# A loop over groups written out as straight-line code, its waits turned from register values into constants

### What does this kernel compute?

```python
scale = (wmax - wmin) / (qmax - qmin)
deq = (clip(round(weight / scale + zero_point), qmin, qmax) - zero_point) * scale
h = layernorm(deq[ids] + BASE_PE) * gamma + beta
q, k, v = (split_heads(layernorm(h) @ W.T + b) for W, b in ((Wq, bq), (Wk, bk), (Wv, bv)))
attn = softmax(where(mask, q @ k.T / 4, -10000)) + 1e-9
h = h + (attn @ v) @ Wo.T + bo
x = layernorm(h)
topk_w, topk_idx = top_k(softmax(x @ router_w), 6)
f_all = [(silu(x @ w_gate[e]) * (x @ w_up[e])) @ w_down[e] for e in range(8)]
y = sum of f_all[topk_idx] * topk_w + shared expert (256 wide)
out = h + y
```

### What was edited?

The loop in `bodies` goes, with its unroll factor. A Python loop writes out the steps for all groups on every engine. The group number is then a Python integer, so each `wait_ge` has a constant, and the addresses of the output store and of the token-id column are constants too. The order of the instructions on each engine stays. The two loops that read the table at the start stay loops.

```diff
-UNROLL = 4
...
             step(3, 2, 1, 0)
-            for a in range(3, 3 + (groups - 5) % UNROLL):
+            for a in range(3, groups - 2):
                 step(a + 1, a, a - 1, a - 2)
-            with eng.Fori(0, (groups - 5) // UNROLL) as r:
-                for k in range(UNROLL):
-                    a = r * UNROLL + (3 + (groups - 5) % UNROLL + k)
-                    step(a + 1, a, a - 1, a - 2)
             step(groups - 1, groups - 2, groups - 3, groups - 4)
```

### What did one profiled run look like?

How to read it: one execution, slowest core, us unless ns; L and a number is a source line. 1 busy time by engine, 2 the same in 40 slices (tenths; PEclk the granted TensorE clock), 3 DMA queues, 4 the chain that set the end, 5 groups by cost and what they waited for, 6 DMA issues and landing times.

```text
span 3342.6 us, 79374 instructions
## 1 busy us (share of the span) xinstructions
PE 3011.4 (90%) x25346; PEld 2639.6 (79%) x25346; DVE 2562.7 (77%) x5949; ACT 1792.1 (54%) x6982; POOL 1448.6 (43%) x1938
## 2 busy tenths in 40 slices
PE   0008999999999999999999999999999999999998
PEld 0006888888888888888888888888888888888887
DVE  8986777777777777777777777777777777777774
ACT  1005565556555555555556555555555555555653
POOL 3002454444444444444445444544444444444533
PEclk9998999999999999999999999999999999999999
DMA  8641111111111111111111110111111111110110
GB/s 299 241 153 26 22 22 27 24 23 21 27 24 24 21 27 24 23 22 27 24 22 22 27 24 21 24 27 24 24 21 27 24 23 22 25 26 20 24 21 10
DMA packets 115652, 130.11 MB, mean 39 GB/s; under 512 B 13404, under 2 KB 103660, under 8 KB 115204
## 3 DMA queue, kind: packets, MB, share of 16 engines
q1 hardware_dynamic: 99488, 101.84, 13.3%
q0 software_dynamic: 6144, 16.79, 1.7%
q10 hardware_dynamic: 9572, 5.91, 0.7%
HBM read 74.15 MB, written 16.78 MB: 27 GB/s over the span
## 4 chain that ended last, share of the span: by engine, by line
PE 89%; issue 1%; ACT 1%; DVE 1%; POOL 0%; SPq 0%; DMA 0%; POOLq 0%; DVEq 0%
PE b_g L851 11%; PE b_g L853 9%; PE b_g L852 9%; PE b_pt L884 7%; PE b_s L852 5%; PE b_s L851 5%; PE b_s L853 5%; PE b_y L851 5%; PE b_y L852 5%; PE b_y L853 4%; PE b_ct L900 4%; PE b_s L870 4%; PE b_m L1020 3%; PE b_m L851 2%; PE b_ct L1001 1%
## 5 line engine op out<-in xcount | busy, mean ns | idle before, releaser
L449 ACT ACTIVATE early<-b_s,nm 128x128 f32<-128x128 f32 x2048 | 725.6, 367 | 358.1 <-DVE nm L641 348.0
L371 POOL TENSOR_TENSOR hh_lo<-late,hh_hi 128x256 fp32r<-128x256 f32 x640 | 473.4, 740 | 716.0 <-ACT hh_hi L462 709.6
L851 PE MATMUL b_g<-z2T_hi,gu_w_hi 128*128 128x256 f32 x2560 | 773.9, 302 | 0.0
L853 PE MATMUL b_g<-z2T_hi,gu_w_lo 128*128 128x256 f32 x2560 | 718.1, 281 | 0.0
L852 PE MATMUL b_g<-z2T_lo,gu_w_hi 128*128 128x256 f32 x2560 | 716.0, 280 | 0.0
L367 POOL TENSOR_TENSOR late<-late 128x256 f32<-128x256 f32 x512 | 392.0, 766 | 653.6 <-ACT late L529 332.5
L685 DVE SCALAR_TENSOR_TENSOR late<-late,b_g 128x256 f32<-128x256 f32 x640 | 268.5, 420 | 411.6 <-ACT late L537 409.6
L851 PEld LDWEIGHTS b_g<-z2T_hi,gu_w_hi 128*128 128x128 f32 x2560 | 486.2, 190 | 75.6 <-issue 58.4
L852 PEld LDWEIGHTS b_g<-z2T_lo,gu_w_hi 128*128 128x128 f32 x2560 | 486.1, 190 | 0.0
L853 PEld LDWEIGHTS b_g<-z2T_hi,gu_w_lo 128*128 128x128 f32 x2560 | 484.4, 189 | 0.0
L449 ACT ACTIVATION_READ_ACCUMULATOR early<-b_s,nm 128x1 f32 x2048 | 416.2, 203 | 0.0
(11 more groups left out here) (152 smaller groups left out, 7188.2 us busy)
## 6 DMA issues: line engine op xcount, KB each, us to landing
early<-in_table SPq DMA_DIRECT2D x58, 866.5 KB, 4.2
kbd<-early SPq DMA_DIRECT2D x512, 64.0 KB, 2.5
out<-late SPq DMA_DIRECT2D x64, 256.0 KB, 2.1
late<-in_table,gi POOLq DMA_INDIRECT x128, 2.8
late<-in_down ACTq DMA_DIRECT2D x1, 1024.0 KB
late<-in_gate ACTq DMA_DIRECT2D x2, 512.0 KB
late<-in_up ACTq DMA_DIRECT2D x2, 512.0 KB
late<-in_wq ACTq DMA_DIRECT2D x1, 256.0 KB
```

The source lines that it names most:

```text
L371: pool.tensor_tensor(hh[1][:, u % HBUF, :], hw[:, u % 2, :], hh[0][:, u % HBUF, :].bitcast(F32), ALU.subtract).then_inc(h_lo, 1)
L449: act.activation(pr[:, q % PRS, j, :], b_s[q % 2][:, SEQ * j:SEQ * j + SEQ], ACT.Exp, bias=nm[:, q, j:j + 1], accum_out=sm[:, s, hd:hd + 1 ...
L851: pe.matmul(dst, lhs[0], rhs[0], start=start, stop=False, **kw)
L853: return pe.matmul(dst, lhs[1], rhs[0], start=False, stop=stop, **kw)
```

### How long did it take before?

| what | value |
|---|---|
| median of three runs | 3343.74 us (3343.53 to 3345.06) |
| the profiled execution's own time | 3344.4 us |
| its span, first to last instruction | 3342.6 us |
| PE busy | 3011.4 us (90%) |
| VectorE busy | 2562.7 us (77%) |
| ScalarE busy | 1792.1 us (54%) |
| GpSimd busy | 1448.6 us (43%) |
| PE's share of the chain that ended last | 89% |
| mean granted clock of PE | 0.992 |

### What was predicted before the run?

The prediction took PE to bound the loop: 13 jumps at 3.0 us each (2.0 us gap, 1.0 us slower clock) make 39 us, so 3343.7 - 39 = 3305 us, range 3301 to 3318.

### Did it help?

The edit saved 1.2% of the run time.

The written-out kernel takes 3304.57 us (median of four, 3302.79 to 3306.04) against 3343.66 us before (median of four): ratio 0.9882, 95% interval 0.9865 to 0.9899, 39.1 us saved. The profiled execution took 3306.04 us, with a span of 3304.2 us against 3342.6 us.

The account below looks back on a forecast made before the run.

Parts of the forecast that it names:

- Register waits cost nothing, and constants alone gain almost nothing: Groups ahead of and in the loop: four written out take 188.12 us, the first looped pass 188.27 us.
- A jump costs 191.23 - 188.2 = 3.0 us: Main loop: 191.23 us per pass with its jump, 188.2 us without; 13 jumps cost 39 us.
- the gaps alone: Weaker case at the loop's jumps: only the 25.9 us of PE gaps go, the clock still falls; 3318 us.
- 2.0 us are gap and 1.0 us slower clock: PE at each jump back: 2.0 us idle in issue, then matmuls at a lower granted clock, 1.0 us.
- The rival: Written-out code is fetched no faster than run: 3.0 us at each of 56 groups, 3473 us; chance of slower 0.04.
- PE sets the time: In the loop, PE's instructions are 89% of the chain that ended last, and the other engines wait for it.

### Why was the prediction right?

The main cause of the 39.1 us: the change took away 13 jumps back to a loop start, at each of which PE stood still for 2.0 us until instructions were fetched again, and lost 1.0 us more at a lower clock. What shows it: with the loop and its register waits kept but only one jump left, the kernel took 3302.79 us, against 3304.57 us written out; and with 58 jumps in a pass so short that no instruction was fetched again, it took 3307.13 us (one execution). In the kernel before, each of the 13 gaps ends 1.6 to 1.9 us after a packet of PE's instruction queue is in.

- Register waits cost nothing, and constants alone gain almost nothing: right. It was read from four groups ahead of the loop (188.12 us) and the first pass in it (188.27 us); the written-out kernel takes 188.14 us there, and the loop cut into two passes of 28 groups has register waits on the same 56 groups and takes 3302.79 us.
- A jump costs 191.23 - 188.2 = 3.0 us, 13 of them 39 us, so 3305 us: right to 0.5 us. The pass length carried the sum because it holds everything a jump does; the gaps alone would have given 3318 us.
- Of the 3.0 us, 2.0 us are gap and 1.0 us slower clock: right as means, 25.9 / 13 = 2.0 and 12.8 / 13 = 1.0. But the clock did not fall each time. After eight of the thirteen gaps it was granted at 0.50 (1.2 GHz) for some microseconds, after five it stayed at 1.00; passes with the fall took about 1.6 us longer (192.17 against 190.52 us).
- The rival, that written-out code stalls on its own fetch at every group, 3473 us: did not come. PE has no idle time in issue, and 45 successive groups take 47.07 us each, though 134 packets of PE's instruction queue arrive between 900 and 2900 us.
- PE sets the time, and the other engines wait for it: right for the kernel as it stood, but only half of the story. With PE written out and the other four engines looping the kernel still took 3334.93 us, since VectorE then stood still for 2.7 us and ScalarE for 1.8 us at each of their own jumps, ahead of work that PE soon needs. With only PE looping it took 3342.58 us. Had the change been made on PE alone, as the argument would have allowed, it would have gained 9 us and not 39. The 3305 us came out because the change was made on every engine, which the argument had not asked for; to that extent it was luck.
- Left out of the prediction: that 3.0 us is no property of a jump. It cost about 0.04 us, which is within the noise, with one step a pass, 3.2 us with two, 7.0 us with three and 3.0 us with four. The prediction needed only the last of these, read off this kernel. With three steps PE went on only after a second packet of its instruction queue was in, so each gap took 5.0 us and not 2.0.

The Trainium skill says in Runtime: NRT & Kernel Launch, section Instruction fetch mechanics, that a taken branch whose target is not in the current 2-page window forces a fetch of the target page before execution goes on, while in straight-line code the next page is fetched during the current one. The traces agree that such a fetch is waited for: gaps of 2.0 us at each jump of the four-step pass, none in 45 written-out groups, and none where no packet was fetched. They do not bear out the sizes: a pass of one group, about 52 KB (an estimate: 3.31 MB / 64 groups), is longer than two packets of 16 KB, and its jumps fetched nothing. The same section of the Trainium skill gives TensorE 128 KiB of instructions; here a pass of two groups, about 104 KB, already paid at each jump.

What stays open: why the jump of the three-step pass needed two packets and that of two and four steps one, and where between 52 and 104 KB the limit lies; no run varied the place of the loop start by itself. What PE does in the 1.3 to 1.9 us between a packet's end and its next matmul no row shows. How VectorE and ScalarE share in the 2.3 us that the other engines' jumps cost once PE had none stays open too. That queue q8 serves PE is read from runs: 3.31 MB whenever PE is written out and 3.82 MB whenever it loops with four steps, whatever the other engines do.

### What carries over to other kernels?

Compare a pass of the loop with the same work written out: if both run in the same trace, as here ahead of the loop, the difference per pass times the jumps is the gain, clock included. Then remove the jump, or make it rare, or make the pass so short that the instruction queues fall silent; constants in place of registers were worth nothing that could be measured. Do it on every engine whose first work behind the jump is wanted at once: engines with 23% (VectorE) and 46% (ScalarE) of their time idle held up PE by 2.3 us per jump once PE's own stall was gone. Expect no steady price: the packets of the queue around one gap tell whether one fetch or two are waited for.

### What did the runs show of the hardware?

- A jump in a loop of one group (about 52 KB of PE code) cost nothing that stands out from the noise (0.04 us), with not one instruction packet in 2000 us; at two groups each jump cost 3.2 us. The program with half as many steps a pass as the kernel before was slower (3394.81 against 3343.85 us), and the one with a quarter as many was as fast as the written-out code: 3307, 3395, 3431, 3344 and 3303 us for 1, 2, 3, 4 and 28 steps a pass.
- With the same register code, the loop with 13 jumps moved 233 packets of 16 KB on PE's instruction queue and that with one jump 209: 24 / 12 = 2 packets more for each jump.
- PE's gap at a jump ended 1.6 to 1.9 us after a packet of its instruction queue was in, in all 13 gaps of the four-step pass; in all 18 of the three-step pass it ended 1.3 to 1.7 us after a second packet was in, and took 4.4 to 5.7 us.
- VectorE and ScalarE stall at their own jumps as well, 2.7 us and 1.8 us on average over 13 jumps, where PE does not jump.
- Gaps of equal cause and nearly equal length (1.8 to 2.4 us) were followed by a granted clock of 0.50 in eight cases of thirteen and by 1.00 in five.
